# Combining the self-attention's values two banks at a time, in another order of steps

**Trace summary.** One profiled execution on the slowest core, in us unless ns is written; L12 is line 12 of the kernel. 1 busy time (PEld: TensorE's weight loads), 2 busy tenths in 40 slices (PEclk: granted clock), 3 DMA queues, 4 the chain that ended last, 5 costly groups with the idle time before them and its releaser, 6 DMA issues.

```text
span 809.9 us, 13705 instructions
## 1 busy us (share of the span) xinstructions
PE 776.7 (96%) x4848; PEld 628.2 (78%) x4848; DVE 653.0 (81%) x1329; ACT 518.6 (64%) x959; POOL 264.5 (33%) x182
## 2 busy tenths in 40 slices
PE   8999999999999999999999999999999999999986
PEld 7988787877878787887878787787878778777764
DVE  5557897979889797988889797988979789888662
ACT  4654947668494856758495766948486584848250
POOL 2123224342433334333424334243233423224210
PEclk9999999999999999999999999999999999999998
DMA  8886566574757667575757667475756655645011
GB/s 328 296 297 231 186 237 216 182 231 158 236 181 235 185 216 223 151 243 179 234 182 230 205 187 238 156 223 185 244 182 212 203 185 192 235 132 168 1 39 41
DMA packets 63443, 159.65 MB, mean 197 GB/s; under 512 B 22288, under 2 KB 22544, under 8 KB 63376
## 3 DMA queue, kind: packets, MB, share of 16 engines
q1 hardware_dynamic: 62336, 158.10, 60.8%
q10 hardware_dynamic: 1040, 0.69, 0.3%
HBM read 154.57 MB, written 4.19 MB: 196 GB/s over the span
## 4 chain that ended last, share of the span: by engine, by line
PE 81%; DVE 9%; ACT 5%; issue 2%; DMA 2%; POOL 0%; ACTq 0%; DVEq 0%; SPq 0%
PE bank_self L309 7%; PE bank_self L311 7%; PE bank_self L310 7%; PE bank_scores L339 7%; PE bank_scores L336 7%; PE bank_scores L337 7%; PE bank_cross_out L362 6%; PE bank_cross_out L365 6%; PE bank_cross_out L363 6%; PE bank_self L302 4%; PE bank_transposed L302 4%; PE bank_scores L302 3%; PE bank_self L426 2%; PE bank_self L376 2%; PE bank_self L420 2%
## 5 line engine op out<-in xcount | busy, mean ns | idle before, releaser
L513 ACT ACTIVATE ctx_high<-ctx_raw 128x1024 fp32r<-128x1024 f32 x256 | 268.5, 1080 | 34.8 <-PE bank_scores L339 21.0
L890 POOL TENSOR_TENSOR ctx_low<-ctx_raw,ctx_high 128x1024 fp32r<-128x1024 f32 x64 | 162.5, 2539 | 317.7 <-ACT ctx_high L513 317.6
L668 DVE TENSOR_TENSOR ctx_low<-ctx_raw,ctx_high 128x1024 fp32r<-128x1024 f32 x192 | 238.5, 1252 | 12.9 <-ACT ctx_high L513 12.5
L362 PE MATMUL bank_cross_out<-ctx_high,cross_probT_high 128*128 128x512 f32 x256 | 109.2, 427 | 10.1 <-DVE cross_probT_low L716 10.0
L336 PE MATMUL bank_scores<-ctx_high,cross_qT_high 128*128 128x512 f32 x256 | 107.5, 420 | 0.0
L365 PE MATMUL bank_cross_out<-ctx_low,cross_probT_high 128*128 128x512 f32 x256 | 101.2, 395 | 0.0
L339 PE MATMUL bank_scores<-ctx_low,cross_qT_high 128*128 128x512 f32 x256 | 100.6, 393 | 0.0
L363 PE MATMUL bank_cross_out<-ctx_high,cross_probT_low 128*128 128x512 f32 x256 | 100.6, 393 | 0.0
L337 PE MATMUL bank_scores<-ctx_high,cross_qT_low 128*128 128x512 f32 x256 | 99.9, 390 | 0.0
L309 PE MATMUL bank_self<-wqkv_high,tokensT_high 128*128 128x512 f32 x192 | 76.4, 398 | 0.5 <-DVE tokensT_low L752 0.5
L595 ACT ACTIVATE self_scores<-bank_self,self_max 128x128 f32<-128x128 f32 x256 | 73.4, 422 | 2.5 <-DVE self_max L779 2.5
(11 more groups left out here) (132 smaller groups left out, 1528.3 us busy)
## 6 DMA issues: line engine op xcount, KB each, us to landing
ctx_raw<-ctxT SPq DMA_DIRECT2D x128, 512.0 KB, 4.0
ctx_raw<-ctxN SPq DMA_DIRECT2D x128, 512.0 KB, 4.4
ctx_raw<-wdT SPq DMA_DIRECT2D x12, 512.0 KB, 6.0
x_in<-x SPq DMA_DIRECT2D x16, 256.0 KB, 5.5
out<-x_normed_third SPq DMA_DIRECT2D x16, 256.0 KB, 5.3
expert_A<-expA SPq DMA_DIRECT2D x31, 128.0 KB, 3.2
expert_B<-expB SPq DMA_DIRECT2D x31, 128.0 KB, 3.0
ctx_raw<-wc SPq DMA_DIRECT2D x2, 512.0 KB, 5.9
```

What stands on the lines that cost most here:

```text
L362: eng.matmul(bank_o[:, :], ph, vh, start=g == 0 and tile == 0, stop=False)
L513: eng.activation(hi[:, n % SPLIT, :], raw[:, slot, :], ACT.Copy).then_inc(ctx_high, 1)
L668: eng.tensor_tensor(lo[:, n % SPLIT, :], raw[:, C_PLACE[n] % RAW, :], f32(hi[:, n % SPLIT, :]), ALU.subtract).then_inc(low_dve, 1)
L890: eng.tensor_tensor(lo[:, n % SPLIT, :], raw[:, C_PLACE[n] % RAW, :], f32(hi[:, n % SPLIT, :]), ALU.subtract).then_inc(low_pool, 1)
```

**Starting point.**

| | before |
|---|---|
| time, median of 3 runs | 809.31 us (808.97 to 809.69) |
| the profiled execution's own time | 811.91 us |
| its span in the profile | 809.9 us |
| TensorE (PE) busy | 776.7 us, 96% |
| VectorE (DVE) busy | 653.0 us, 81% |
| ScalarE (ACT) busy | 518.6 us, 64% |
| GpSimd (POOL) busy | 264.5 us, 33% |
| chain that ended last | PE 81%, DVE 9%, ACT 5% |

**Reference program.**

```python
x = x + _L0_xattn_ref(_layernorm(x, axis=-1), ctx_1024)
x = x + _L0_attn_ref(_layernorm(x, axis=-1), ...)
x = x + _L0_ffn_ref(_layernorm(x, axis=-1), ...)

# self-attention, after the rotary embedding of half of q and k
scores = jnp.einsum('bhqd,bhkd->bhqk', q, k) * scale
scores = jnp.where(causal[None, None], scores, -jnp.inf)
att = jax.nn.softmax(scores, axis=-1)
y = jnp.einsum('bhqk,bhkd->bhqd', att, v)
return y.transpose(0, 2, 1, 3).reshape(b, t, c) @ Wc

# experts
gates = _gates(x[:, 0, :], Wr)
mid = jnp.einsum('blh,erh->belr', x, A)
expert_out = jnp.einsum('belr,ehr->belh', mid, Bw)
return x + jnp.einsum('be,belh->blh', gates, expert_out)
```

**Patch.** VectorE's `combine` takes two banks in each of its three instructions (reciprocal of the sums, sum of the three parts, multiplication). For this the four banks are one PSUM tensor, and the waits for them count pairs. In the last batch the experts' second product, the final sum and the store are done in two halves of the columns, the second half in the other bank. All five engines' orders differ, and there is one filler step more. Cut to its core:

```diff
-WARM, WARM_EARLY = 22, 11
+WARM, WARM_EARLY = 23, 11
...
 ROUND = {
-    "pe": "eSsTTVtVTtvVVvTttVVvQvVyVSoSSSnfSpgppSrmrS",
-    "dve": "aLGLgMrQrivLMmLLeMNsTszLsThsLhcTcLhThcclLyLRXLoMnfL",
+    "pe": "VtTVVvvQVyVSoSSSnfSpgSpprrmSeSsTTVtVtTVtvv",
+    "dve": "LaLGLQgrriLMvmeMMNLsTsssTLzLhhLTcLhhTclLLyRXLoMnf",
...
 LAST = {
-    "pe": "eSsTTVtVtTvtVVvtVTVvQvVyVSoSSSnfSSgppprmSSersTTtVVVtTtVvvTVVtvVvQVySSSonSSfpgpSprSSrmeTsTVVVTtVT"
-          "tvtVQvVtvVvVySSoSnSfpgppSSSSmrreTsTTVtVtTVvtvVtvVVvVyVonDpprfpgrsDDttvmvttDvveyDoDDDfgDDDme",
+    "pe": "VVtTVvvQVyVSoSSSnfSpgSprprmSeSsTTVtVTtVtvTvVVtVvvQVyVSoSSSnfSgpSpprmrSSesTTTVVtTVVtVVttvvVvQvVyS"
+          "oSSnSfSpgppSSSmrreTTsTVVTVtVtVtVvtVvQvvVSySonSSpfprgSpSSSrmeTTsVTVtVtvVtvVTtVvvVyVonDpprfprDgsDt"
+          "ttvvtmvveyDoDDDfgDDDDDme",
...
-    "dve": "LGaMLgLrLriMQmLveMNssTsLsThLLhTRchTzcLhcclLLXynLMoafLQGMLLzgirMrLvMNmeLTsTsLsLLhTsThhRlcchccLLyX"
-           "MLnofaGgLLLrrMvLMiMmNeLTsssLLTshhLcchTLhTRccyXnaorfGrvgsssshihcmchhcceyofGgime",
+    "dve": "LaGLLgQLMrLriMmvMNeTsTLssLzLTLsRhThhhcclLLyXLonMfLaLGgLLriMQLMrvMNmLeTsTsszTsLLhhThLhLclcLRyXMnL"
+           "oaLfGrgLMLriMLvMNmLeLTsssTLLhTshcLhhRTcyXnaorfGrvsgssshhhchimcyeofGgime",
...
         bank_t = ps("bank_transposed", [P, 512])
 
-        bank_b = [ps(f"bank_self{i}", [P, 512]) for i in range(4)]
+        banks_b = ps("bank_self", [P, 4, 512])
+        bank_b = [banks_b[:, i, :] for i in range(4)]
 
         landed = [sem(f"piece_landed{r}") for r in range(RAW)]
...
         ctx_high, cross_exp, probT_high, q_high = sem("ctx_high"), sem("cross_exp"), sem("probT_high"), sem("q_high")
         tok_high, rope_copied, v_top, v_mid = sem("tokens_high"), sem("rope_copied"), sem("v_top"), sem("v_mid")
         qT_ready, kT_ready, self_exp, p_high = sem("qT_ready"), sem("kT_ready"), sem("self_exp"), sem("p_high")
+        last_ffn = sem("last_ffn")
         third_copied, gate_exp, w_high = sem("third_copied"), sem("gate_exp"), sem("weights_high")
 
         dve_step = sem("vector_step")
...
         x1_of = lambda b: x1s[:, b % 2, :]
         low_of = lambda n: (low_dve, low_count(n, "d")) if LOW_BY[n % NPB] == "d" else (low_pool, low_count(n, "p"))
 
+        parts = lambda b: [slice(0, D)] if b < NB - 1 else [slice(0, D // 2), slice(D // 2, D)]
         out_bank = lambda b: bank_s[0] if b >= WIDE else bank_b[2]
         expert_bank = lambda b: bank_s[1] if b >= WIDE else bank_b[3]
-        every_fourth = lambda ap, j: ap.rearrange("p (g j d) -> p g j d", g=HG, j=4)[:, :, j, :]
 
...
                                   ).then_inc(experts_B_landed, 16)
 
             def store(b):
-                go.wait_ge(summed, b + 1)
-                eng.dma_start(out[b], xn3[:, :]).then_inc(stored, 16)
+                for i, n in enumerate(parts(b)):
+                    go.wait_ge(summed, b + i + 1)
+                    eng.dma_start(out[b, :, n], xn3[:, n]).then_inc(stored, 16)
 
             in_order("sp", {"P": piece, "x": tokens, "E": experts, "O": store})
-            eng.wait_ge(stored, 16 * NB)
+            eng.wait_ge(stored, 16 * (NB + 1))
 
...
                     go.wait_ge(w_low, 12)
                 if b:
                     if j < 2:
-                        go.wait_ge(y_moved, 4 * (b - 1) + j + 1)
+                        go.wait_ge(y_moved, 2 * b - 1)
                     elif b > WIDE:
-                        go.wait_ge(y_moved, 4 * (b - 1) + 3)
+                        go.wait_ge(y_moved, 2 * b)
                     else:
                         go.wait_ge(attended, b)
                 project(bank_b[j], w_hi, w_lo, j * D).then_inc(projected, 1)
...
                 go.wait_ge(rope_parts, 2 * b + 2)
                 go.wait_ge(v_rest, b + 1)
                 if b > WIDE:
-                    go.wait_ge(y_moved, 4 * b)
+                    go.wait_ge(y_moved, 2 * b)
                 elif b:
                     go.wait_ge(summed, b)
                 for j in range(4):
...
                 last.then_inc(self_valued, 1)
 
             def turn_y(b):
-                go.wait_ge(y_ready, 4 * b + 4)
+                go.wait_ge(y_ready, 2 * b + 2)
                 transpose4(bank_t[:, :], chunks(y)).then_inc(y_turned, 1)
 
             def project_out(b):
...
                     if b > WIDE:
                         go.wait_ge(attended, b)
                 else:
-                    go.wait_ge(y_moved, 4 * b + 3)
+                    go.wait_ge(y_moved, 2 * b + 2)
                 project(out_bank(b), wc_hi, wc_lo, 0).then_inc(attended_raw, 1)
 
             def turn_third(b):
...
             def experts_out(b):
                 go.wait_ge(mid_scaled, b + 1)
                 go.wait_ge(experts_B_landed, 32 * (b + 1))
-                eng.matmul(expert_bank(b)[:, :], midT[:, :], yb[:, :], start=True, stop=True).then_inc(ffn_raw, 1)
+                for i, n in enumerate(parts(b)):
+                    if i:
+                        go.wait_ge(attended, b + 1)
+                    last = eng.matmul((expert_bank, out_bank)[i](b)[:, n], midT[:, :], yb[:, n], start=True, stop=True)
+                    if b == NB - 1:
+                        last.then_inc(last_ffn, 1)
+                if b < NB - 1:
+                    last.then_inc(ffn_raw, 1)
 
             def keep_busy(k):
                 go.wait_ge(ident_landed, 16)
...
                 eng.tensor_tensor(p_lo[:, j, :], bank_b[j][:, :], p_hi[:, j, :], ALU.subtract).then_inc(p_low, 1)
 
             def combine(k):
-                b, j = divmod(k, 4)
-                o4 = bank_b[j][:, 0:4 * VW].rearrange("p (g n) -> p g n", n=VW)
-                y3 = every_fourth(y[:, :], j)
-                go.wait_ge(self_valued, k + 1)
+                b, i = divmod(k, 2)
+                pair = slice(2 * i, 2 * i + 2)
+                o4 = banks_b[:, pair, 0:4 * VW].rearrange("p j (g n) -> p j g n", n=VW)
+                y4 = y[:, :].rearrange("p (g j d) -> p j g d", g=HG, j=4)[:, pair, :, :]
+                go.wait_ge(self_valued, 2 * k + 2)
                 if b:
                     go.wait_ge(y_turned, b)
-                    go.wait_ge(y_ready, k - 3)
-                step(eng.reciprocal(sinv[:, j, :].unsqueeze(2), o4[:, :, 3 * DH:VW]))
-                eng.tensor_reduce(y3, o4[:, :, 0:3 * DH].rearrange("p g (i d) -> p g d i", i=3), AX.X,
+                    go.wait_ge(y_ready, k - 1)
+                step(eng.reciprocal(sinv[:, pair, :].unsqueeze(3), o4[:, :, :, 3 * DH:VW]))
+                eng.tensor_reduce(y4, o4[:, :, :, 0:3 * DH].rearrange("p j g (i d) -> p j g d i", i=3), AX.X,
                                   ALU.add).then_inc(y_moved, 1)
                 last_step()
                 go.wait_ge(y_moved, k + 1)
-                eng.tensor_tensor(y3, y3, sinv[:, j, :].unsqueeze(2).to_broadcast([P, 4, DH]),
+                eng.tensor_tensor(y4, y4, sinv[:, pair, :].unsqueeze(3).to_broadcast([P, 2, HG, DH]),
                                   ALU.mult).then_inc(y_ready, 1)
 
             def y_low(b):
...
                                   ALU.mult).then_inc(mid_scaled, 1)
 
             def sum_out(b):
-                go.wait_ge(ffn_raw, b + 1)
                 go.wait_ge(residual, b + 1)
-                eng.tensor_tensor(xn3[:, :], expert_bank(b)[:, :], x1_of(b), ALU.add).then_inc(summed, 1)
+                for i, n in enumerate(parts(b)):
+                    if b < NB - 1:
+                        go.wait_ge(ffn_raw, b + 1)
+                    else:
+                        go.wait_ge(last_ffn, i + 1)
+                    eng.tensor_tensor(xn3[:, n], (expert_bank, out_bank)[i](b)[:, n], x1_of(b)[:, n], ALU.add).then_inc(summed, 1)
 
             eng.memset(powm[:, :], -0.5).then_inc(powm_set, 1)
             in_order("dve", {"b": mask_copies, "L": low_part, "Q": first_statistics, "z": first_norm, "l": query_low, "M": move_scores,
```

More of the change, by code:

```diff
@@ L35 @@
 WIDE = NB - 2
-WARM, WARM_EARLY = 22, 11
+WARM, WARM_EARLY = 23, 11
 LOW_BY = "dddpdddpdddpdddp"
 FIRST = {
[L44 to L49, removed]
+    "pe": "DDDDDDQWSSSWWWSSWSSSWWDWTWVVTWTTWVVWVVDQDVVSDSDnSpSpSpSrrSSsTTtVVTtVVtvvTVtVvVvQVySoSSSnfSpgSppr"
+          "mSerSsTTVtVttVTv",
+    "act": "HHHHQHWHWWHHWWHHWEHWHTWEEWHETHTWWHTHWHWHQHWHnHrHrHHvHHqukHHEETxxTHEHmExTmHmHTx",
+    "dve": "bQLLzLlLWWLWMLMWLMMNWLWLWQTWLWTLTWWLzTWLlLWRXnLWaMLMrLQrvLzMLMNssTLLsTLsLhThhTcLhLc",
+    "pool": "1LLL1LL2rrL1v",
+    "sp": "xPPPPPPPPPPPPPPPPPPxPPPPPPPPPPPPPPPPPPPxPPPPPPPPPPPPPPPPPPPxPPEPOP",
 }
 SKIP = {
[4 rows of a table removed]
[4 rows of a table added]
     "sp": {"O": 1, "P": 1},
@@ L58 @@
 ROUND = {
-    "pe": "eSsTTVtVTtvVVvTttVVvQvVyVSoSSSnfSpgppSrmrS",
-    "act": "gHrvHHHqkHuHEETExxTmxHmHETxHmmTHQHyHHHnHHfr",
-    "dve": "aLGLgMrQrivLMmLLeMNsTszLsThsLhcTcLhThcclLyLRXLoMnfL",
-    "pool": "1vLLL23rLr+",
-    "sp": "PPPPPOPxPPPPEPPPPPP",
+    "pe": "VtTVVvvQVyVSoSSSnfSpgSpprrmSeSsTTVtVtTVtvv",
+    "act": "HHmmTHHQHyHHnHfHHHHrgrvHuHqkHEETExTxxmmHETx",
```

(20 more changed lines are left out.)

**Effect.** The kernel now needs 0.56% more time.

The changed kernel takes 814.1 us (median of 4 runs, 813.81 to 815.73); the kernel before takes 809.14 us beside it. The ratio is 1.0056, with a 95% interval of 1.0040 to 1.0072. The prediction was 806.4 us in a range of 802.5 to 810.3; the time lies above it and on the other side of no change.

What follows compares the result with a forecast made beforehand. The prediction took TensorE to bound the kernel, busy 49.08 of 50 us in a steady stretch. Gains of 1.9 us at the end and 1.0 from 600 to 700 us gave 809.3 - 2.9 = 806.4 us, range 802.5 to 810.3.

Steps and rivals of the forecast that it cites:

- 1.9 at the end: Last combinations, wait for expert rows and last product: pair, fillers holding the clock, halved sum and earlier store save 1.9 us.
- 1.0 in the late batches: Stretches from 600 to 700 us, TensorE 1.1 and 0.8 us less busy: another order may recover 1.0 us.
- 0.4 for the pair: Chain at the end: combining two banks as a pair takes about 0.4 us off it.
- 1.0 for a last product at full clock behind two more fillers: End: if two more fillers hold the clock, the last products lose about 1.0 us.
- 0.5 for the halved sum and store: End: halved sum (0.69 to about 0.35 us) and earlier first store give about 0.5 us.
- fit into the idling: End: two more fillers of eight transpositions, 0.9 us each, fit into TensorE's 2.2 us of idling.
- The pair's price: VectorE's combination of two banks: about 1513 ns instead of 1992, saving 0.96 us per batch, 15 us in all.
- the kept wait for the probabilities: TensorE's largest listed wait, 10.0 us in 12 times before the first low-half value product, was expected to stay.
- the rounds don't shorten: Steady rounds: VectorE's saving of 0.96 us per batch shortens no round by itself.
- an engine off the path: VectorE, busy 43.3 of 50 us against TensorE's 49.08, was taken as off the path, so its saving shortens no round.
- The rival that the prediction named: Last pair combined late, TensorE waits some 0.5 us per batch before y: about 815 us; chance of slower overall 0.18.

**Why the prediction was wrong.**

**The main cause was left out of the sum.** The forecast was 2.9 us faster: 1.9 at the end, 1.0 in the late batches, and nothing, without a reason, for the beginning, whose order changes too. The kernel is 5.0 us slower (814.1 against 809.14 us), and 3.5 us of that come from one step in the first 14 us. The new order gives VectorE the copies of identity and mask as its first step. They wait for the constants, and the copy of the mask begins only at 7.62 us, so the statistics of the first batch start at 7.77 instead of 3.73 us. The normalization behind them then begins 0.02 us after a GpSimd subtraction and takes 2.60 instead of 0.55 us. TensorE transposes the first query at 13.70 us instead of 10.05. With this one step moved back behind the first low parts (VectorE's subtractions that split a piece of the context), and nothing else changed, the query is transposed at 10.62 us and the ratio to the kernel before falls from 1.0056 (1.0040 to 1.0072) to 1.0013 (1.0000 to 1.0025): 0.43%, or 3.5 us. The intervals don't meet. By the traces the lead stays to the end: 2.8 us at the cross-attention of batch 1 (counted from 0), 2.7 at that of batch 15, 2.9 in the span.

Set side by side, the traces of the changed kernel and of the kernel before show less: the cross-attention of batch 1 is formed only 0.5 us later (109.66 against 109.17 us). But the profiled execution of the kernel before was 2.8 us longer than its median. In its first 65 us TensorE waited 1.5 us for a piece of weights, and then had a mean granted clock of 0.83 for 10 us:

```profile
PE bank_self L376 <- DMA ctx_raw<-wdT: 1.5, 1, 1.5
...
50.00:60.00 10.00, 10.00 (x60) 8.77 (x58) 4.53 (x6) 5.05 (x8) 2.35 (x1) 0.83 0.79 274
```

The changed kernel with the old order up to the first batch's second norm shows neither, and formed the cross-attention of batch 0 at 61.91 instead of 64.74 us, by the same order. If a usual execution of the kernel before is like that, the changed kernel is some 3.3 us behind at batch 1; this is an estimate from two traces (0.5 + 2.8).

A second test did not confirm the beginning: with all of the old order up to the first batch's second norm the kernel took 814.35 us (1.0041, 1.0029 to 1.0052), where 810.5 to 812 had been expected, and this interval meets the changed kernel's. Its trace was 1.5 us ahead at batch 1, and 2.0 us were lost again in batch 14, in a collision of VectorE and GpSimd. Nor does it bring back all of the beginning: the old order reaches the cross-attention of batch 0 later (61.91 us against 60.39 in the new order with the one step moved) and then needs 44.4 us to that of batch 1, where the new order needs 46.3 to 46.7; this kernel has the slower part of each. So the 3.5 us are what the one step costs within the new order; what the old beginning as a whole would save was not measured apart from this.

**The late batches went the other way.** The prediction took 1.0 us as recovered between 600 and 700 us, on the ground that TensorE was less busy there. The changed order lost 1.6 us more between the cross-attention results of batches 11 and 15 (188.26 against 186.65 us). 1.07 us of this is one wait:

```profile
648.51 0.63 PE L304 MATMUL bank_scores<-identity,cross_prob 128*128 128x128 f32 x4 [1.07 <-DVE cross_probT_low L725]
```

In batch 13 the order puts three transpositions of probabilities in a row, and the third goes into the bank of the first, which VectorE has to split before. Batch 14 is another 0.9 us longer and batch 15 0.6 us shorter, for reasons that were not followed. A gap in a profile says that there is room, not that another order fills it. The loss repeats, with batches 13 and 14 at 48.87 and 48.50 us in the changed code with the old order up to the eleventh batch and the new one behind it; it was not undone by itself.

**The end was sized too well.** The prediction gave it 1.9 us: 0.4 for the pair, 1.0 for a last product at full clock behind two more fillers, 0.5 for the halved sum and store. From the cross-attention of batch 15 to the end the changed kernel takes 51.36 us against 51.20: nothing was gained. Two of the terms came true. The last product took 1.13 us at a granted clock of 1.00 instead of 2.08 at 0.50, and what follows it 2.8 us instead of 3.2. It is the clock that shortens the product and not its halves: in the old order with pairs, halved but at a clock of 0.50, it took 2.08 us too. The pair's 0.4 us did not come: from batch 15's cross-attention to the transposition of `y` it is 29.28 us against 28.91. And the step that failed is that two more fillers "fit into the idling" at 0.9 us each. Two stretches of the changed kernel behind the gate's product (busy us of TensorE, its weight loads, VectorE, ScalarE and GpSimd, then TensorE's granted clock, DMA share and GB/s):

```profile
802.00:804.00 2.00, 2.00 (x11) 2.00 (x10) 0.00 (x0) 0.00 (x0) 0.00 (x0) 0.50 0.39 90
804.00:807.00 3.00, 3.00 (x25) 2.81 (x24) 0.00 (x0) 0.00 (x0) 0.00 (x0) 0.89 0.45 120
```

The clock was at 0.50, the lower of its two levels (1.2 of 2.4 GHz), for part of the fillers; before them TensorE had stood idle for 0.51 and 1.25 us while the last norm and the gate were computed. All five fillers took 6.23 us and the expert products began 6.4 us after the gate's, against 5.2 in the kernel before. In the changed code with the old order up to the eleventh batch and the new one behind it, the same fillers ran at full clock, took 4.57 us, and the products began 5.3 us after the gate's, on the arrival of the expert rows:

```profile
824.32 4.57 PE L312 MATMUL bank_cross_out<-identity 128*128 128x128 f32 x40
```

The same two gaps of 0.51 and 1.25 us stood ahead of them there, so the gaps alone don't decide; what lowered the clock stays open. So some 1.1 us of the end's gain was lost to the fillers. At the lower clock they cost what they were to save.

Added up by the traces, the changed kernel loses 0.5 us up to batch 1, nothing to batch 11, 1.6 to batch 15 and 0.2 to the end, 2.3 in all. With the estimate of 3.3 for the first stretch it is 5.1 us, where the runs show 5.0.

**What was right, and how far.** The pair's price was right (1539 ns against 1513 predicted, two single banks 1992), and the kept wait for the probabilities too (9.1 us against 10.0). So was that the rounds don't shorten: both kernels take 46.29 us a batch between batches 1 and 11. But "an engine off the path" was too simple a reason. Between the self-attention's probabilities and `y`, TensorE hangs directly on VectorE: with the new order and single banks, 0.9 us more on VectorE per batch, the kernel took 854.75 us (1.0567, 1.0532 to 1.0603), and with pairs in the old order 838.32 (1.0351, 1.0318 to 1.0384). The pairs didn't buy time; without them the new order is far slower.

In those two runs a collision is at work, which accounts for a part of their loss: in at least seven rounds of each, a low part of VectorE begins 0.04 to 0.27 us after one of GpSimd and takes 3.4 us instead of 1.22, and in one such round of each TensorE waits 1.7 to 2.0 us behind it. In most rounds of the kernel before and of the changed one VectorE begins 0.3 to 0.4 us ahead, and GpSimd takes 3.0 to 3.2 instead of 2.4. The Trainium skill, "SBUF — State Buffer", section "Who interferes with whom", says that an instruction of VectorE with two inputs in SBUF and one of GpSimd that reads SBUF exclude each other for their whole length, and: "Issue order, not op shape, decides who blocks." The traces agree: VectorE's piece of 3.44 us ended 1.07 us after GpSimd's of 2.41. The same section of the Trainium skill names `tensor_scalar` among the instructions that can take the shared ports. The normalization, a `tensor_scalar`, bears it out with its 2.60 us behind 2.34 of GpSimd.

Most of VectorE's saved time was given back in such collisions. The combinations fell from 63.8 to 49.3 us, and VectorE's busy time stayed at 653: the gate's subtraction rose from 2.2 to 9.0 us in all, the low parts from 238.5 to 242.0, the first normalization from 8.6 to 11.4, together 13.1 of the 14.5. The gate's subtraction takes 0.87 to 1.00 us in nine batches and ends there 0.01 to 0.03 us after a subtraction of GpSimd; in the other seven, with none beside it, it takes 0.14 or 0.15. For the normalization two cases show the same (2.60 and 1.19 us). For the low parts it is argued from their unchanged shapes.

The rival that the prediction named, TensorE waiting 0.5 us per batch for `y`, did not come: that wait is 0.5 us in the whole run. That its time of about 815 us is near the measured 814.1 is chance.

**What to carry to other kernels.**

When the order of all steps changes, read the first 15 us of the new order step by step against the arrival of its data: here a wait put ahead of the first step of the critical chain was still in the time at the last batch, though the step itself takes 0.23 us a copy. In a steady round in which TensorE is busy nearly all the time, a shorter instruction on another engine bought nothing here, but it shifts that engine by half a microsecond, and whether VectorE or GpSimd then begins first went with up to 2 us of waiting a round. Price fillers at the clock that they may really run at, and place them so that the transfer they cover ends after them.

**What was not expected of the hardware.**

Two subtractions of equal shape (128x1024) on VectorE and GpSimd that overlap are served one after the other: 0.04 us decided between 1.22 and 3.44 us on VectorE. An order of steps can depend on it: swapping one of two matched parts cost 28 and 45 us where both together cost 5, and these collisions were a part of that. And a stretch in which TensorE was busy without a gap, with 128-column transpositions, still had a granted clock of 0.50 for 2 us, while in another kernel the same transpositions behind the same gaps ran at 1.00.
